# Maxima, norm shifts, key-half sums and one score unit's banks in a gated attention and expert block

**Trace summary.** One profiled execution on the slowest core, in us unless ns is written; L12 is line 12 of the kernel. 1 busy time (PEld: TensorE's weight loads), 2 busy tenths in 40 slices (PEclk: granted clock), 3 DMA queues, 4 the chain that ended last, 5 costly groups with the idle time before them and its releaser, 6 DMA issues. The chain is left out here.

```text
span 180.0 us, 6187 instructions
## 1 busy us (share of the span) xinstructions
PE 165.3 (92%) x2616; PEld 132.4 (74%) x2616; DVE 137.8 (77%) x311; ACT 84.9 (47%) x178; POOL 91.1 (51%) x77
## 2 busy tenths in 40 slices
PE   7878999769979999899999999999999799999992
PEld 7755576548756787687878877787867688788992
DVE  1659687748789687959888988989996669998541
ACT  3099976495594813865545035723111533223110
POOL 0226223774249699525713559718806355305880
PEclk9999999987999999999999999999999999999998
DMA  5994000000000850000001920000049200029601
GB/s 160 284 416 181 4 9 5 4 0 4 4 0 7 277 193 4 2 0 5 4 0 42 328 111 2 4 2 0 4 101 340 90 0 0 4 70 271 245 2 58
DMA packets 5595, 14.56 MB, mean 81 GB/s; under 512 B 1088, under 2 KB 1472, under 8 KB 5568
## 3 DMA queue, kind: packets, MB, share of 16 engines
q1 hardware_dynamic: 5136, 13.71, 22.9%
q10 hardware_dynamic: 432, 0.47, 1.2%
HBM read 13.06 MB, written 1.11 MB: 79 GB/s over the span
## 5 line engine op out<-in xcount | busy, mean ns | idle before, releaser
L360 POOL TENSOR_TENSOR hg<-h,gates 128x512 f32<-128x512 f32 x32 | 41.0, 1289 | 33.8 <-DVE h L864 20.0
L502 ACT ACTIVATE th<-A 128x512 f32<-128x512 f32 x32 | 19.2, 599 | 47.4 <-PE A L1296 47.2
L326 POOL TENSOR_TENSOR m_exp<-rest_in,m_all 128x512 fp32r<-128x512 f32 x16 | 16.8, 1050 | 34.6 <-DVE m_all L741 34.5
L1341 PEld LDWEIGHTS Y<-W,hg 128*128 128x128 f32 x256 | 31.7, 191 | 3.4 <-issue 1.3
L1341 PE MATMUL Y<-W,hg 128*128 128x128 f32 x256 | 33.4, 278 | 0.4 <-POOL hg L360 0.4
L852 DVE SCALAR_TENSOR_TENSOR sl<-th,A 128x512 f32<-128x512 f32 x32 | 21.7, 679 | 7.5 <-ACT th L502 7.4
L864 DVE SCALAR_TENSOR_TENSOR h<-A,sl 128x512 f32<-128x512 f32 x32 | 21.8, 681 | 3.5 <-PE A L1296 3.3
L731 DVE TRANSPOSE_TENSOR_REDUCE m_part<-SC 128x32 f32<-128x1024 f32 x14 | 17.4, 1246 | 6.4 <-PE SC L1214 6.3
L493 ACT ACTIVATE P<-SC 128x512 f32<-128x512 f32 x28 | 15.6, 606 | 10.1 <-PE SC L1225 10.0
L1214 PE MATMUL SC<-q_blk,kT 32*32 32x128 f32 x896 | 16.6, 276 | 2.9 <-ACT P L493 1.7
L1214 PEld LDWEIGHTS SC<-q_blk,kT 32*32 32x32 f32 x896 | 12.7, 104 | 6.7 <-issue 3.7
(11 more groups left out here) (125 smaller groups left out, 308.0 us busy)
## 6 DMA issues: line engine op xcount, KB each, us to landing
gates<-gate_rows SPq DMA_DIRECT2D x16, 512.0 KB, 5.8
W<-in_w SPq DMA_DIRECT2D x3, 576.0 KB, 8.4
xc<-in_x SPq DMA_DIRECT2D x4, 256.0 KB, 8.2
out_y<-x SPq DMA_DIRECT2D x4, 256.0 KB, 6.7
ctxT<-in_ctx_t SPq DMA_DIRECT2D x3, 256.0 KB, 9.2
rest_in<-in_rest_w SPq DMA_DIRECT2D x1, 454.0 KB, 6.5
ctxT<-in_ctx_t ACTq DMA_DIRECT2D x1, 256.0 KB, 4.7
first_in<-in_first_w ACTq DMA_DIRECT2D x1, 133.0 KB, 3.5
```

What stands on the lines that cost most here:

```text
L326: pool.tensor_tensor(m_exp[u % 2][:].rearrange("p (k c) -> p k c", c=QUAD), eye.unsqueeze(1).to_broadcast([D, 16, QUAD]), m_all[u % 2][:, ...
L360: pool.tensor_tensor(hg[j % GATED][:], h[at % ACTS][:], gates[n % 2][:, e - 1, :], ALU.mult)\
L502: act.activation(th[at % 2][:], up_bank(n, e, 0), ACT.Tanh, scale=0.5).then_inc(th_ready, 1)
L1341: last = pe.matmul(Y0[:, t * D:(t + 1) * D], hidden[:, t * D:(t + 1) * D], W2[:, e, :], start=(e == SHARED and t == 0), stop=(e == EXPERTS ...
```

**Starting point.**

| | before |
|---|---|
| median of 2 runs | 181.68 us (181.6 to 181.76) |
| the profiled execution, its own time | 181.83 us |
| its span in the profile | 180.0 us |
| TensorE matmul busy | 165.3 us (92%) |
| VectorE busy | 137.8 us (77%) |
| ScalarE busy | 84.9 us (47%) |
| GpSimd busy | 91.1 us (51%) |
| mean granted TensorE clock | 0.988 |

**Task.**

```python
q = layernorm(x) @ Wq.T + bq                # 16 heads of 8
k, v = ctx @ Wk.T + bk, ctx @ Wv.T + bv
attn = softmax(q @ k.T / sqrt(8), axis=-1)  # 64 keys
x = x + tanh(g_xattn) * ((attn @ v) @ Wo.T + bo)
xf = layernorm(x)
scores = softmax(xf @ router_w)
_, sel = top_k(scores + expert_bias, 2)
y_e = (silu(xf @ w1[e]) * (xf @ w3[e])) @ w2[e]        # e in sel
shared = (silu(xf @ sw1) * (xf @ sw3)) @ sw2
x = x + tanh(g_ffn) * (shared + sum(scores[e] * y_e))
```

**Patch.** Four edits, and a new order of the calls on all engines. First, the small maximum (`batch_max`, 128x32 to 128x16) is a reduction of one input over a view that puts the two halves last, where it was an elementwise maximum of two inputs. Second, minus mean times the inverse root, which VectorE made in `norm_shift`, is split: VectorE writes minus the mean (`less_mean`) ahead of the variance, and GpSimd multiplies right behind its power in `inverse_root`. Third, the sum of the two key halves on GpSimd (`add_keys`) is made for one tile at a time, 12 calls of 128x512 where there were 6 of 128x1024, and TensorE waits for each tile. Fourth, score unit (1, 1) uses the banks A13 too, and waits for the exponentials of one unit fewer.

```diff
-            return A13 if n == 0 and w % 2 else SC
+            return A13 if 4 * n + w in (1, 3, 5) else SC
...
-            def add_keys(n, half):
-                at = 2 * n + half
+            def add_keys(n, t):
+                at, tile = 2 * n + t // 2, PAIRS * n + t
                 pool.wait_ge(p_ready, 4 * (at + 1))
                 if at > 3:
-                    pool.wait_ge(av_mm, 2 * (at - 1))
-                p = P[at % 2]
-                pool.tensor_tensor(P_sum[at % 2][:], p[:, :, 0], p[:, :, 1], ALU.add).then_inc(psum_ready, 1)
+                    pool.wait_ge(av_mm, tile - 3)
+                p = P[at % 2][:, t % 2]
+                pool.tensor_tensor(P_sum[at % 2][:, t % 2], p[:, 0], p[:, 1], ALU.add).then_inc(psum_ready, 1)
...
             def inverse_root(n, k):
                 pool.wait_ge(var_ready[k], n + 1)
                 pool.tensor_tensor(rstd[k][n][:], veps[k][n][:], minus_half[:], ALU.pow).then_inc(rstd_ready[k], 1)
+                if n or k:
+                    pool.wait_ge(mean_ready[k], n + k)
+                    pool.wait_ge(rstd_ready[k], n + 1)
+                    pool.tensor_tensor(shift_by[k][n][:], less_mean[k][n][:], rstd[k][n][:], ALU.mult)\
+                        .then_inc(shift_ready[k], 1)
...
                 dve.wait_ge(moments[k], PAIRS * (n + 1))
+                if n or k:
+                    dve.tensor_scalar(less_mean[k][n][:], mv[k][n][:, :, 0], -1.0, None, ALU.mult)\
+                        .then_inc(mean_ready[k], 1)
                 dve.tensor_scalar(veps[k][n][:], mv[k][n][:, :, 1], EPS, None, ALU.add).then_inc(var_ready[k], 1)
...
-            def norm_shift(n, k):
-                dve.wait_ge(rstd_ready[k], n + 1)
-                dve.scalar_tensor_tensor(out=shift_by[k][n][:], in0=mv[k][n][:, :, 0], scalar=-1.0, in1=rstd[k][n][:],
-                                         op0=ALU.mult, op1=ALU.mult).then_inc(shift_ready[k], 1)
...
-                parts = m_part[u % 2][:].rearrange("p (g k c) -> p g k c", g=4, k=2)
-                dve.tensor_tensor(m_all[u % 2][:].rearrange("p (g c) -> p g c", g=4), parts[:, :, 0, :],
-                                  parts[:, :, 1, :], ALU.max).then_inc(m_ready, 1)
+                parts = m_part[u % 2][:].rearrange("p (g k c) -> p g c k", g=4, k=2)
+                dve.tensor_reduce(m_all[u % 2][:].rearrange("p (g c) -> p g c", g=4), parts, AX_X, ALU.max)\
+                    .then_inc(m_ready, 1)
...
-                if n == 0 and w > 1:
+                if 1 < u < 7:
                     pe.wait_ge(p_ready, 2 * (u - 1))
-                if n == 1 and w == 0:
-                    pe.wait_ge(p_ready, 2 * (u - 1))
-                if n == 1 and w > 0 or n > 1:
+                if u > 6:
                     pe.wait_ge(p_ready, 2 * u)
...
-                    if t % 2 == 0:
-                        pe.wait_ge(psum_ready, half - 1)
+                    pe.wait_ge(psum_ready, at - PAIRS + 1)
```

The first up products (`up1`, `up3` of chunk 0, e = 0) accordingly wait for 12 exponentials where they waited for 8. Of the new order, a part of TensorE's list and a part of VectorE's:

```diff
             attention(0, 2)
+            scores(1, 1)
             attention(0, 3)
             shift(1, 0, 0)
+            keys_values(1, 1)
+            project_out(0, 2)
+            project_out(0, 3)
             shift(1, 0, 1)
-            project_out(0, 2)
-            scores(1, 1)
-            keys_values(1, 1)
-            project_out(0, 3)
             shift(1, 1, 0)
...
             finish(1)
+            hidden(2, 3)
             residual(3, 2)
             residual(3, 3)
             x2_stats(3, 2)
             x2_stats(3, 3)
-            finish(1)
             norm_var(3, 1)
-            hidden(2, 2)
-            norm_shift(3, 1)
-            silu(2, 3)
-            hidden(2, 3)
             silu(2, 4)
             hidden(2, 4)
```

More of the change, by code:

```diff
@@ L106, in block_program @@
         rstd = [[sb(f"rstd{k}_{n}", [D, PAIRS]) for n in range(NCH)] for k in range(2)]
+        less_mean = [[sb(f"less_mean{k}_{n}", [D, PAIRS]) for n in range(NCH)] for k in range(2)]
         shift_by = [[sb(f"shift_by{k}_{n}", [D, PAIRS]) for n in range(NCH)] for k in range(2)]
@@ L381, in _ @@
             spread_max(0, 1)
+            spread_max(0, 2)
             residual_in(0)
-            spread_max(0, 2)
             spread_max(0, 3)
+            inverse_root(2, 0)
+            split_low3(0)
             spread_max(1, 0)
-            inverse_root(2, 0)
             residual_in(1)
+            spread_max(1, 1)
             split_low1(0)
-            spread_max(1, 1)
             inverse_root(0, 1)
             add_keys(1, 0)
-            split_low3(0)
+            add_keys(1, 1)
             spread_max(1, 2)
+            split_low3(1)
+            inverse_root(3, 0)
             spread_max(1, 3)
             split_low1(1)
-            add_keys(1, 1)
-            split_low3(1)
+            add_keys(1, 2)
+            add_keys(1, 3)
+            spread_max(2, 0)
             split_low1(2)
-            residual_in(2)
-            spread_max(2, 0)
-            split_low3(2)
             weigh(0, 1)
-            inverse_root(3, 0)
+            spread_max(2, 1)
             weigh(0, 2)
-            spread_max(2, 1)
-            weigh(0, 3)
             inverse_root(1, 1)
             add_keys(2, 0)
+            weigh(0, 3)
+            spread_max(2, 2)
             weigh(0, 4)
-            spread_max(2, 2)
+            add_keys(2, 1)
+            residual_in(2)
             weigh(0, 5)
+            split_low3(2)
             spread_max(2, 3)
             weigh(0, 6)
-            add_keys(2, 1)
             weigh(0, 7)
+            add_keys(2, 2)
             spread_max(3, 0)
             weigh(0, 8)
+            add_keys(2, 3)
             spread_max(3, 1)
-            residual_in(3)
             weigh(1, 1)
@@ L423, in _ @@
             inverse_root(2, 1)
+            add_keys(3, 1)
             spread_max(3, 2)
+            residual_in(3)
             weigh(1, 3)
@@ L429, in _ @@
             spread_max(3, 3)
+            add_keys(3, 2)
+            add_keys(3, 3)
             weigh(1, 7)
-            add_keys(3, 1)
             weigh(1, 8)
             weigh(2, 1)
+            weigh(2, 2)
             inverse_root(3, 1)
-            weigh(2, 2)
             weigh(2, 3)
@@ L587, in _ @@
             probs(0, 2, 0)
+            split_high3(0)
             probs(0, 2, 1)
             keys_out(1, 0)
-            split_high1(0)
-            split_high3(0)
             probs(0, 3, 0)
             probs(0, 3, 1)
+            x_norm(2)
             values_out(1, 0)
+            split_high1(0)
             probs(1, 0, 0)
-            probs(1, 0, 1)
-            keys_out(1, 1)
             split_high3(1)
             values_out(1, 1)
+            keys_out(1, 1)
+            probs(1, 0, 1)
             probs(1, 1, 0)
@@ L627, in _ @@
             probs(2, 0, 1)
+            split_high1(2)
+            values_out(2, 1)
+            keys_out(2, 1)
             tanh_half(0, 4)
@@ L652, in _ @@
             tanh_half(1, 2)
+            keys_out(3, 1)
             probs(3, 0, 0)
[L654 removed]
             probs(3, 0, 1)
             tanh_half(1, 3)
+            tanh_half(1, 4)
+            values_out(3, 1)
+            tanh_half(1, 5)
             probs(3, 1, 0)
             probs(3, 1, 1)
[L659 to L661 removed]
             tanh_half(1, 6)
             x2_norm(2)
+            x2T_out(2)
             tanh_half(1, 7)
[L665 removed]
             probs(3, 2, 0)
@@ L911, in _ @@
             batch_max(0, 1)
-            bias_out()
             x_stats(2)
             norm_var(2, 0)
+            x_stats(3)
             quad_max(0, 2)
+            bias_out()
             batch_max(0, 2)
-            x_stats(3)
+            inverse(0, 0)
             quad_max(0, 3)
             batch_max(0, 3)
-            inverse(0, 0)
             normalise(0, 0)
+            norm_var(3, 0)
             inverse(0, 1)
@@ L929, in _ @@
             normalise(0, 2)
+            quad_max(1, 1)
             inverse(0, 3)
-            x2_stats(0, 0)
+            normalise(0, 3)
+            batch_max(1, 1)
+            residual(0, 2)
             x2_stats(0, 1)
-            residual(0, 2)
-            normalise(0, 3)
             x2_stats(0, 2)
-            quad_max(1, 1)
-            batch_max(1, 1)
             residual(0, 3)
@@ L940, in _ @@
             norm_var(0, 1)
-            norm_shift(2, 0)
-            norm_shift(0, 1)
-            norm_var(3, 0)
             quad_max(1, 2)
             batch_max(1, 2)
-            x2_low(0)
             inverse(1, 0)
             normalise(1, 0)
+            x2_low(0)
+            inverse(1, 1)
             logits(0)
+            normalise(1, 1)
             logit_max(0)
             logit_diff(0)
-            inverse(1, 1)
+            silu(0, 0)
+            residual(1, 0)
             exp_sum(0)
-            silu(0, 0)
             quad_max(1, 3)
+            batch_max(1, 3)
             exp_inverse(0)
-            batch_max(1, 3)
-            normalise(1, 1)
+            expert_score(0)
+            x2_stats(1, 0)
+            hidden(0, 0)
```

(249 more changed lines are left out.)

81 lines of the change are left out of this document (38 added, 43 removed).

**Effect.** New time over old: 0.969, so faster.

The changed kernel took 176.25 us (median of 11 runs, 175.37 to 179.77) beside 181.74 us for the kernel before (10 runs): a ratio of 0.969 with a 95% interval of 0.965 to 0.973. Medians count all executions; ratios and their intervals leave out the slow ones, which lie over 1.5% above the fastest of the same kernel.

What follows compares the result with a forecast made beforehand. TensorE was taken to bound the kernel, its matmuls busy 165.3 of 180.0 us. The sum was 181.7 - 0.8 - 0.2 - 0.4 - 0.5 + 0.2 = 180.0 us, range 177.6 to 182.4 us.

Steps and rivals of the forecast that it cites:

- The norm shifts: Taking them from VectorE frees about 9 us net there, but TensorE seldom waits for VectorE: 0.5 us gain.
- The key-half sums: On GpSimd, near 14.6 us in all, in halves; first tile up to 1.2 us sooner, off the path: 0.
- The score unit's own banks: Can take at most the 1.7 us in which TensorE's scores waited for exponentials; counted as 0.8 us gain.
- the spread maximum: TensorE's 1.0 us wait for it partly stays, as an earlier unit also gives an earlier maximum: 0.2 us gain.
- a risk: GpSimd products hold back a maximum or weighted hidden layer TensorE needs, in an order that no longer fits: about 183.5 us.
- The clock: Lower clock from 30 us on, about 0.5 and 1.2 us lost, may come back by a quarter: 0.4 us gain.
- The small maximum: On VectorE, takes 189 ns now, 3.0 us in all; nothing counted for its new form.
- the slower case: Each of seven GpSimd products takes 1018 ns like the power before it: about 183.5 us; slower by over 2% 0.06.
- the six more sums: Six more calls, together with the seven products added on GpSimd, cost 0.2 us on the path.

**Why the prediction was wrong.**

The forecast was 180.0 us (177.6 to 182.4), within 2% of before; the kernel took 176.25 us, a ratio of 0.969 (0.965 to 0.973). **The main cause of the gain is that VectorE is held up less behind GpSimd.** A norm shift is a product of 128x4 with two inputs in SBUF. Of the seven, each of the four that started behind a running GpSimd operation lasted until that one ended: 0.15 us when GpSimd is free, 2.31 us beside a key-half sum of 2.35 us. The SiLU behind it on VectorE came late, and TensorE idled for it. Taking the shifts off VectorE alone gave a ratio of 0.985 (0.980 to 0.989); making the sums half as long alone gave 0.984 (0.980 to 0.989), and the trace shows that same shift at 1.23 us and the TensorE gap behind it gone. All four edits in the old order of calls gave 0.975 (0.965 to 0.985), against 0.969 for the whole change.

- **The norm shifts were sized by the engine and not by the path: the step that failed.** The forecast saw that VectorE gets about 9 us free, said that VectorE is seldom what TensorE waits for, and counted 0.5 us. It read the mean of 761 ns as work to be saved, and not as a stall with TensorE's work queued behind it. The kernel with this edit alone was 2.4 us below the kernel before (180.57 beside 182.97 us). TensorE's waits for the SiLUs of the experts were 2.2 us in the trace of before, nearly all in two gaps of 1.0 us, and both stood behind a norm shift; with the edit 0.2 us are left. Put back into the changed kernel, the shifts cost 1.0% (ratio 0.979).
- **The key-half sums were counted as 0, off the path: also wrong.** No TensorE wait named them in the kernel before, but they set how long VectorE stood still. Alone they gave as much as the shifts (179.64 beside 182.39 us), though the gap of 1.0 us that went in the trace is only a part of that. Put back into the changed kernel as sums over two tiles, they cost all of the gain (0.999, 0.994 to 1.004): TensorE waited 3.1 us for them in place of 1.2, and a router comparison of 0.42 us took 2.63 us beside one. The two gains share TensorE's gap at 72 us of the old trace, so they do not simply add.
- **The score unit's own banks, counted as 0.8 us and 0.2 us for the spread maximum, are not priced.** In the changed kernel the scores' waits for exponentials fell from 1.7 to 0.8 us, and the wait of 1.0 us for the spread maximum is gone. But with all edits in the old order the wait of 1.33 us for exponentials went, and TensorE waited 1.8 us for the normalised chunk shortly after. In the new order the unit cannot go back without moving its scores; moved, the kernel was at 1.005, with waits of 2.5 us for exponentials and 1.7 us for a normalisation, and a clock of 0.954 to 0.972.
- **The new order was not priced as a term, only as part of a risk.** With all operations in their old form, and only the banks changed, it made the kernel slower, 1.021 (1.011 to 1.031). With the edits, the step from 0.975 to 0.969 is what it may add; the intervals overlap, so how much is open. In the traces it takes away TensorE's waits of 1.0 us for the spread maximum of unit (1, 1) and 1.4 us for the keys and values of chunk 2, which were still there with the four edits in the old order, and brings one of 1.2 us for a key-half sum.
- **The clock, counted as 0.4 us.** It did rise: 9 of 12 executions of the changed kernel had a mean of 0.997 or more, against 0.978 to 0.991 in 13 executions of the kernel before beside an experiment. But the profiled ones differ by 4.3 us in span at 0.988 and 0.990, so it is no main cause. What it adds is open: the changed kernel took 175.8 us in the median of the executions at 0.997 or more, and 177.45 and 177.06 us in the two at 0.990, some 1.4 us apart; yet dummy products in the idle time around 36 us brought the old kernel's clock to 1.000 with a ratio of 0.999 (0.995 to 1.002), with what the dummies themselves cost in it.
- **The small maximum, counted as 0.** Its mean went from 189 to 177 ns. Put back, the ratio was 0.974 (0.969 to 0.979), which does not tell it from nothing.
- **The products on GpSimd** were feared at 1 us each in the slower case; they took 202 ns on average, and no wait in TensorE's list names one. What they and the six more sums cost on the path, counted as 0.2 us, no run shows by itself.

**What to carry to other kernels.**

When a tiny operation shows a mean far above its minimum (761 ns on average, 154 at least), look at what GpSimd ran beside each instance; where the two end together, the excess is a stall of everything behind it in VectorE's queue, and its price is TensorE's gap behind the next producer, not the operation's own busy time. Here such stalls went when the two-input operation moved to GpSimd, and became shorter when the GpSimd operation was cut in two. The maximum made as a reduction was never held up, which gave no gain clear of the measurement. An order of calls tuned for one set of operations can lose with another (here 1.021), so an order is judged with its edits and not by itself.

**What the runs showed of the hardware that was not expected.**

- Not only two-input operations are slow beside GpSimd: the small scaling of the mean by -1.0 (128x4, float32) took 169 ns at its quickest, and 632 and 450 ns beside GpSimd in the changed kernel, each time ending within 0.04 us of the GpSimd operation. The Trainium skill (SBUF — State Buffer, "Who interferes with whom") names tensor_scalar among the operations that can contend, in a mode with conditions on the operands; no run here shows which mode this one was in.
- Seven dummy products brought the granted clock of the kernel before from about 0.989 to 1.000, with no gain in time that was clear of the measurement. In the other direction, every execution with unit (1, 1) back in its old banks in the new order had 0.972 or less: TensorE was busy for 5.80 of the 10 us from 30 us on, and the clock was 0.83 there and 0.65 in the 10 us behind.
- Halving a GpSimd addition cost little: 128x1024 took 2441 ns and 128x512 took 1308 ns on average, so cutting six into twelve added 1.0 us of GpSimd time in all.
